# Graph kernel: sums of the two convolutions by groups of four units, and another engine that tells of landed rows in the first

### What does this kernel compute?

```python
def gcn_conv(x, src, dst, W, b, n):
    h = x @ W
    ...
    norm = dinv[s] * dinv[d]
    msg = h[s] * norm[:, None]
    out = jax.ops.segment_sum(msg, d, num_segments=n)
    return out + b
...
x = gcn_conv(x, src, dst, W1, b1, n)          # 256 -> 128
x = jax.nn.relu(batch_norm(x, g1, be1))
feats.append(x)
x = gcn_conv(x, src, dst, W2, b2, n)          # 128 -> 64
x = jax.nn.relu(batch_norm(x, g2, be2))
feats.append(x)
cat = jnp.concatenate(feats, axis=1)
return jax.nn.relu(cat @ Wfc + bfc)
```

### What was edited?

TensorE waits for rows, one-hots and free sums once in four units and tells VectorE once in four. The four sums of a group lie side by side in one PSUM bank, and the ring of four banks holds sixteen sums in place of four. In the first convolution, ScalarE waits for the landed blocks and tells TensorE of two pairs at a time, and SyncE does only the freeing of blocks. In the second, SyncE does both as before, also two pairs at a time.

```diff
-    AHEAD = 4
+    GROUP = 4
...
+        def part(n):
+            at = n % GROUP * width
+            return sums[:, n // GROUP % R, at:at + width]
...
+        def announce(eng, b, r):
+            for k in range(PB * b, PB * b + PB):
+                eng.wait_ge(rows_in[k], 32 * (r + 1))
+            eng.sem_inc(rows_ready, PB)
...
             @block.sync
             def _(sp):
-                def announce(b, r):
-                    for k in range(PB * b, PB * b + PB):
-                        sp.wait_ge(rows_in[k], 32 * (r + 1))
-                        sp.sem_inc(rows_ready, 1)
...
                     for v in range(NB):
                         release(regs[v])
-                        announce((v - LEAD) % NB, i if v >= LEAD else i - 1)
+                        if fc:
+                            announce(sp, (v - LEAD) % NB, i if v >= LEAD else i - 1)
...
-            if fc:
+            if not fc:
+                @block.scalar
+                def _(act):
+                    for b in range(BLOCKS):
+                        announce(act, b % NB, b // NB)
+                    act.sem_inc(rows_ready, UL * UITERS - TILES + 1 - PAIRS)
+            else:
...
                     for b in range(UL):
                         n = m * UL + b
-                        dve.wait_ge(sum_done, n + 1 + 2 * UL)
-                        dve.wait_ge(add_done, n + R)
+                        if b % GROUP == 0:
+                            dve.wait_ge(sum_done, n + GROUP + USED)
+                        dve.wait_ge(add_done, n + R * GROUP)
                         t = flat[:, bass.ds(tiles[b] * width, width)]
-                        nc.vector.tensor_tensor(t, t, sums[:, b % R, 0:width], ALU.add).then_inc(add_done, 1)
+                        nc.vector.tensor_tensor(t, t, part(n), ALU.add).then_inc(add_done, 1)
...
-                dve.sem_inc(add_done, R)
+                dve.sem_inc(add_done, R * GROUP)
...
                     for b in range(UL):
                         n = m * UL + b
-                        pe.wait_ge(rows_ready, needs[b] & COUNTS)
-                        pe.wait_ge(onehot_done, n + 1)
-                        pe.wait_ge(add_done, n + 1 + R - AHEAD)
+                        if b % GROUP == 0:
+                            pe.wait_ge(rows_ready, needs[b + GROUP - 1] & COUNTS)
+                            pe.wait_ge(onehot_done, n + GROUP)
+                            pe.wait_ge(add_done, n + GROUP)
                         for j in range(2):
-                            last = nc.tensor.matmul(sums[:, b % R, 0:width], S[:, u * CH + 2 * b + j, :],
+                            last = nc.tensor.matmul(part(n), S[:, u * CH + 2 * b + j, :],
                                                     flat[:, bass.ds(slots[b] * (2 * width) + j * width, width)], start=j == 0, stop=j == 1)
-                        last.then_inc(sum_done, 1)
+                        if b % GROUP == GROUP - 1:
+                            last.then_inc(sum_done, GROUP)
```

More of the change, by code:

```diff
@@ L1700, in _ @@
                 sp.wait_ge(s_free, 1)
-                for b in range(NB - LEAD):
-                    announce(b, 0)
+                if fc:
+                    for b in range(NB - LEAD):
+                        announce(sp, b, 0)
                 with sp.Fori(1, BLOCKS // NB) as i:
@@ L1711, in _ @@
                     release(regs[b - done])
[L1712 to L1715, removed]
+                    if fc:
+                        announce(sp, (b - LEAD) % NB, (b - LEAD) // NB)
+                if fc:
+                    for b in range(BLOCKS - LEAD, BLOCKS):
+                        announce(sp, b % NB, b // NB)
+                    sp.sem_inc(rows_ready, UL * UITERS - TILES + 1 - PAIRS)
             @block.gpsimd
```

### What does the profiler show before the change?

How to read it: one execution, slowest core, us unless ns; L and a number is a source line. 1 busy time by engine, 2 the same in 40 slices (tenths; PEclk the granted TensorE clock), 3 DMA queues, 4 the chain that set the end, 5 groups by cost and what they waited for, 6 DMA issues and landing times. The chain is left out here.

```text
span 6812.0 us, 113289 instructions
## 1 busy us (share of the span) xinstructions
PE 4717.2 (69%) x27189; PEld 3567.2 (52%) x27409; DVE 3617.7 (53%) x10995; ACT 2122.3 (31%) x6088; POOL 4811.0 (71%) x4797
## 2 busy tenths in 40 slices
PE   2699999999999995555555555556666666666655
PEld 2566666666666664444444444445554455554543
DVE  5588888888888887333333333333333333333324
ACT  3577777777777776000000000002000000000001
POOL 2777777677777754777777777773777777777775
PEclk9899999999999998555555555555555555555556
DMA  5777776777777756222222222122111111111115
GB/s 183 247 213 214 214 220 211 216 215 215 220 220 217 216 172 205 53 53 53 53 53 53 53 53 53 53 53 60 34 34 34 35 34 35 35 34 34 33 27 164
DMA packets 518284, 778.47 MB, mean 114 GB/s; under 512 B 144324, under 2 KB 394972, under 8 KB 517481
## 3 DMA queue, kind: packets, MB, share of 16 engines
q0 software_dynamic: 176288, 376.45, 21.4%
q1 hardware_dynamic: 303586, 359.85, 16.6%
q10 hardware_dynamic: 37783, 34.96, 1.6%
HBM read 693.70 MB, written 81.14 MB: 114 GB/s over the span
## 5 line engine op out<-in xcount | busy, mean ns | idle before, releaser
L1724 POOL DMA_INDIRECT c_g<-conv_table,c_idx x3128 | 2963.0, 947 | 1074.9 <-issue 952.4
L1803 PE MATMUL c_sums<-c_g,acc 128*128 x7040 | 1968.2, 440 | 1678.8 <-SPq L1687 1608.4
L1803 PEld LDWEIGHTS c_sums<-c_g,acc 128*128 128x128 f32 x7040 | 1623.3, 322 | 2176.2 <-issue 2164.9
L1036 POOL DMA_INDIRECT acc<-gat_table,ga_idx x1564 | 1589.8, 1016 | 628.7 <-issue 443.9
L1767 DVE TENSOR_TENSOR acc<-acc,c_sums 128x128 f32 (+1 forms) x1760 | 447.4, 254 | 2652.9 <-PE c_sums L1803 2440.2
L1415 PE MATMUL ga_sums<-ga_wg,ga_S 128*128 128x265 f32 x3520 | 923.4, 405 | 10.2 <-DVE ga_wg L1288 9.9
L1752 DVE TENSOR_SCALAR acc<-iota_row,c_dcol 128x128 f32<-128x128 f32 x3520 | 805.0, 322 | 1.4 <-issue 0.5
L1365 PE MATMUL ga_dstp<-ga_oht,ga_h 128*128 128x256 bf16 x5280 | 729.1, 275 | 70.2 <-DMA ga_att<-attr_rows 42.9
L1415 PEld LDWEIGHTS ga_sums<-ga_wg,ga_S 128*128 128x128 f32 x3520 | 643.2, 193 | 179.7 <-issue 54.0
L1221 DVE SCALAR_TENSOR_TENSOR ga_prod<-acc,ga_a_dst,ga_dstp 128x512 f32<-128x512 f32 x880 | 623.5, 737 | 100.7 <-ACT acc L1073 92.5
L1908 ACT COPY acc<-t_tp 128x512 f32<-128x512 f32 (+1 forms) x25 | 14.3, 576 | 1989.7 <-PE t_tp L1926 1989.7
(11 more groups left out here) (247 smaller groups left out, 3633.8 us busy)
## 6 DMA issues: line engine op xcount, KB each, us to landing
ga_h<-h_parts SPq DMA_DIRECT2D x880, 192.0 KB
ga_dl<-dl_rows SPq DMA_DIRECT2D x110, 512.0 KB
c_g<-conv_table,c_idx POOLq DMA_INDIRECT x3128, 2.5
acc<-gat_table,ga_idx POOLq DMA_INDIRECT x1564
h_parts<-h_split SPq DMA_DIRECT2D x14, 1344.0 KB
gat_table<-h_out SPq DMA_DIRECT2D x14, 952.0 KB
x_rows<-md_x SPq DMA_DIRECT2D x14, 896.0 KB
fc_x<-x_rows ACTq DMA_DIRECT2D x98, 128.0 KB
```

The lines of the kernel that those rows point to most:

```text
L1036: pool.indirect_dma_start(G[:, (v * PC + j) * HROW:(v * PC + j + 1) * HROW], None, gat_table, bass.IndirectOffsetOnAxis(idx[:, c:c + 1], 0 ...
L1724: pool.indirect_dma_start(G[:, c % (2 * SLOTS), :], None, table, bass.IndirectOffsetOnAxis(idx[:, c:c + 1], 0)).then_inc(rows_in[c // 2 % ...
L1803: last = nc.tensor.matmul(sums[:, b % R, 0:width], S[:, u * CH + 2 * b + j, :], flat[:, bass.ds(slots[b] * (2 * width) + j * width, width) ...
```

### What were the times without the change?

| what | value |
|---|---|
| median of three runs | 6807.76 us |
| profiled execution, its own time | 6813.92 us |
| its span in the trace | 6812.0 us |
| TensorE busy | 4717.2 us, 69% |
| VectorE busy | 3617.7 us, 53% |
| ScalarE busy | 2122.3 us, 31% |
| GpSimd busy | 4811.0 us, 71% |

### Faster or slower?

About level: a run takes 0.27% more time than it did.

The changed kernel takes 6825.94 us, the median of 21 runs, beside 6806.19 us for the kernel before in 21 runs: a ratio of 1.0027 with a 95% interval from 1.0020 to 1.0034, so 20 us slower, and between 14 and 23. The profiled execution took 6838.56 us, with a span of 6836.7 us.

A forecast was written before the change was run, and what follows sets the result against it. GpSimd's gathers were taken to bound both convolutions, about 3,900 us of the 6,808. An unchanged pace of 1.25 us a gather plus about 5 us for the two convolutions' ends gave 6812 us, range 6801 to 6823 us.

The forecast's parts named there:

- GpSimd's gathers, one after another, bound both convolutions: In both convolutions: GpSimd issues 3128 gathers one after another at 1.25 us each, about 3,900 us of the 6,808.
- None of the waits and signals taken away sets GpSimd's pace: In both convolutions: only TensorE and SyncE lose waits and signals, so GpSimd's pace stays 1.25 us a gather.
- The ends cost 2.6 us each: At each convolution's end: two more units, 1.7 us, and three adds, 0.9 us; about 5 us in all.
- The handing over to ScalarE doesn't show: When TensorE hears of a landed block shifts by parts of a microsecond, which the ring of blocks hides.
- The strongest way to be slower: In the gathers: late-freed blocks stall GpSimd 2.2 us per ring trip, 170 us more; slower by over 0.2% had chance 0.08.

### Why was the prediction wrong?

It said 6812 us, between 6801 and 6823, and no difference that matters; slower by over 0.2% had a chance of 0.08. The kernel took 6825.94 us, 0.27% more than the kernel before. The main cause is that GpSimd's gathers got slower where they now start under VectorE's one-hots (the 0 and 1 matrices that TensorE multiplies by), 8.5 us, beside 7.0 us at the ends of the two convolutions. The sum had 5 us for the ends and nothing for the gathers.

- *GpSimd's gathers, one after another, bound both convolutions.* Right: 1.25 us a gather before and after, and none of them stood idle for a free block longer than the usual 0.30 us. That is why small disturbances of a gather went straight into the time.
- *None of the waits and signals taken away sets GpSimd's pace, so the pace stays 1.25 us.* This is the step that failed. The groups set no wait of GpSimd's, but they set when VectorE works. Before, VectorE followed each unit (the matmuls and the add of one pair's part for one tile), and 83% of its runs of four one-hots began 125 to 625 ns after a gather's start. Where a run still reached the next gather's start, it was mostly with its last one-hot, and a gather lost time in few of these meetings: 43 of the 557 gathers that started under a one-hot took over 960 ns. By groups of four, 84% of the runs begin 625 to 1250 ns after a gather's start and nearly all lie across the next, with any of their four one-hots: 198 of 828 such gathers took over 960 ns, among them all 147 that started 80 to 130 ns into a one-hot (32 before). In all, gathers over 960 ns rose from 49 to 201, and from first to last gather the convolutions took 1959.0 and 1963.2 us, where it had been 1956.7 and 1957.0. Two runs on the chip pin it down. With only the one-hots' constant operand moved to PSUM, the gathers over 960 ns fell to 9 and the ratio to the kernel before from 1.0027 to 1.0009 (0.9998 to 1.0019). With the runs of one-hots only moved ahead of the adds, by two adds, they fell to 35 and the ratio to 1.0005 (0.9996 to 1.0013).
- *What VectorE and GpSimd share.* The traces show that either can hold the other up. With both operands in SBUF a one-hot took 266 to 533 ns in the changed kernel and a gather 944 to 1080 ns; with one operand in PSUM, one-hots took 337 to 351 ns and all but 3 of the gathers at most 962. The Trainium skill, SBUF — State Buffer, section "SBUF: two separate sides", has a rule for it: VectorE and GpSimd share a pair of SBUF ports by an exclusive lock, "not a bandwidth split", and of a GpSimd operation and a VectorE instruction that is in a two-port mode, or has two SBUF inputs while GpSimd reads SBUF, the one that starts first has the pair for its whole instruction. The traces agree that either side may wait, but not that it waits for a whole instruction: 630 of the 828 gathers that start under a one-hot stay within 960 ns, and the longest is 136 ns above the shortest (1080 against 944), where a one-hot has a median of 279. The Trainium skill, VectorE: DVE Perf Modes, section "Why PSUM operands drop a tier", says that an operand in PSUM rules the two-port mode out; that fits the 341 ns of a one-hot in place of 279, but no run here shows that the one-hots were in that mode with both operands in SBUF. So that the two engines get in each other's way over the one-hots' SBUF operand is shown; by what port or lock is not.
- *The ends cost 2.6 us each.* Right in kind, but the term was too small: 3.5 us each. The two more units cost the 1.7 us that were forecast. The four adds after the last matmul took 1.95 us from the start of the first to the end of the last, and not the 1.16 of four adds of 0.29 us: each add waits for the one before it, which left 0.51 us between the first and the second and 0.14 us before each of the others. With the last four units taken one by one again, the ends were 4.3 and 2.9 us shorter and the ratio 1.0017 (1.0008 to 1.0026).
- *The handing over to ScalarE doesn't show.* Right: with SyncE telling of the rows in both convolutions and the groups kept, the gathers took 1958.9 and 1963.3 us from first to last, within 0.1 us of the changed kernel, and the ratio was 1.0022 (1.0013 to 1.0031).
- *The strongest way to be slower was that the ring of blocks for the gathered rows comes free too late, 6980 us.* The sign was that of the outcome, the mechanism was not: the ring never ran dry, and the way that did it was not among those weighed.

With both costs taken away together, the one-hots' operand in PSUM and the last four units one by one, the ratio is 1.0001 (0.9992 to 1.0009). The two explain 15.4 us in the profile, against 20 us between the medians with an interval from 14 to 23; whether the other 4 to 5 us are more than scatter stays open. The profiled executions can't tell, because the start of the convolutions alone lies anywhere from 2690 to 2723 us in them. In all seven changed kernels the ratio is higher than the trace from the first gather on would give, by 0.0001 to 0.0013, but all seven are held against one trace of the kernel before.

### What carries over to other kernels?

Where GpSimd's gathers set the pace, a burst of VectorE instructions that read and write SBUF alone can disturb them, as the one-hots did here. The adds, which read one operand from PSUM, did not: 221 gathers started under one of them in the traces before and after, and none took over 960 ns. A change of signalling that touches neither engine's work can still move the one's bursts onto the other's starts. Look at the sum and the tail of the bounding instruction's durations, not at its median, and at where the other engine's runs lie against its starts; shifting the burst by two adds or taking one operand from PSUM was enough here. And a stage that is drained by groups pays for the whole last group at its end: forecast that from the time of the group and of all its follow-up work, waits between them included.

### What did the runs show of the hardware that was not expected?

Where a GpSimd gather and a VectorE one-hot meet, either may lose: a run of 0.87 us was stretched to 1.06 us beside a gather of 0.95 us, and a gather to 1.02 us beside a run that kept its 0.87 us. Which of them loses depends on tens of nanoseconds: in the changed kernel all 147 gathers that started 80 to 130 ns into a one-hot took over 960 ns, and none of the 255 that started over 150 ns into one. A one-hot that reads its row from PSUM is slower by 62 ns at the median (341 against 279), and the kernel is faster for it.

TensorE's granted clock rose without the kernel gaining from it. The view by stretches, with busy time of PE, PEld, DVE, ACT and POOL, then the granted clock, the DMA share and GB/s; a stretch of the first convolution before:

```profile
2800.00:3300.00 500.00, 263.84 (x900) 206.31 (x900) 162.28 (x700) 0.00 (x0) 378.42 (x400) 0.50 0.20 53
```

and after:

```profile
2800.00:3300.00 500.00, 200.62 (x911) 186.21 (x910) 156.78 (x703) 0.00 (x0) 378.41 (x400) 0.62 0.20 53
```

With single units the clock stays at its lower level, 1.2 GHz (0.50). With four units back to back, up to 3.78 us of matmuls and then a pause, the mean is 0.62, so part of the stretch ran at 2.4 GHz: of the 220 groups of the first convolution, 133 ran wholly at the lower level, in 3.78 us, and 24 wholly at the higher, in 2.05. TensorE was busy 63 us less of the 500, and most of that is not the clock: the stretch holds 56 groups, which at 3.78 us each would be 212 us in place of the 264 of before, so that by this estimate about 52 us come from units that follow each other without a break, and 11 us from the clock. GpSimd did its 400 gathers in both.
